# A fused audio tower on one core: token rows stored in expert order, and the shared expert taken out of the tile loop into a stage of its own

## The chip, the cores and the metric

The kernel runs on one core of one Trainium2 chip. A core has five engines that run side by side: TensorE (PE; its weight loads are shown as PEld), VectorE (DVE), ScalarE (ACT), GpSimd (POOL) and SyncE (SP). SP, ACT and POOL can start DMA transfers; 16 DMA engines carry them. The metric is the device time of one execution in microseconds (us), median of several.

## The reference

```python
def reference(x, ...):                         # x: 64 x 375 x 128, f32
    h = _L0_tok_ref(x, ...)                    # four tanh layers each way, mean of 5, pooled by 2 -> 64 x 187 x 128
    h = h + _L0_attn_ref(_layernorm(h), Q, V)  # 8 heads, softmax over 187 tokens
    h = h + _L0_ffn_ref(_layernorm(h), ...)

def _L0_ffn_ref(x, gate_w, w1, w2, w3, sw1, sw2):
    logits = xf @ gate_w.T                     # 8 experts, D = 128, I = 512
    wts, idx = jax.lax.top_k(logits, 1)
    wts = jax.nn.softmax(wts, axis=-1)         # one expert: its weight is 1
    comb = jnp.einsum('nke,nk->ne', jax.nn.one_hot(idx, E), wts)
    h = silu(einsum('nd,eid->nei', xf, w1)) * einsum('nd,eid->nei', xf, w3)
    y = jnp.einsum('nei,edi->nd', h * comb[:, :, None], w2)
    y = y + gelu(xf @ sw1.T) @ sw2.T           # the shared expert, for every token
    return y.reshape(x.shape)
```

Everything is f32. Each of the 11,968 tokens goes through one of eight routed experts and through the shared expert.

## The kernel before

The first phase works on pairs of sequences (32 pairs, 384 columns each with padding). Its loop has one iteration for each pair, cut in 12 steps, and each iteration works on five pairs at once: the tanh layers of pair a, queries and layernorm of b, scores and softmax of c, the rest of the attention and the second layernorm of d, and gate, ranks and places of e. Each engine runs its own program in a fixed order, written out by hand in `step`, and waits on semaphores. Iterations 32 and 33 are the drain, in which only d and e are left.

For pair d the rows (normalised row and residual side by side, 1 KB) go to `row_store` in DRAM with five DMAs of SP (L323). For pair e POOL scatters the token numbers, 4 bytes each, into a sorted list `lists` with three indirect DMAs (L459).

The second phase takes the tokens in 101 tiles of 128, sorted by expert (VectorE computes a table: the place in the list of each tile, and its expert). For tile t:

- SP loads the 128 token numbers (L337), and the tile's w1 and w3 (2 x 256 KB, L344) into one of four slots, as soon as the slot's last reader is done;
- POOL gathers the 128 rows from `row_store` (L474) and, at the end, scatters the 128 results to the output (L481);
- TensorE transposes the tile (L1059), multiplies by w1 and w3 (`up`, L1071, 8 matmuls of 128x128), by the shared expert's sw1 (L1080, 4), by sw2 (L1092, 4) and by the expert's w2 (L1096, 4); it works ahead, so that `up` of tile t+1 stands before the last multiplications of t;
- ScalarE does the copy of the transposed tile (L566), the tanh of silu (L573) and the shared expert's gelu (L579); VectorE multiplies (L833, L838) and adds the residual (L846).

One f32 matmul of 128 columns stands in the trace as two MATMUL records. A transposition is one.

## Time and profile before

| | |
|---|---|
| median of 3 runs | 1633.92 us (1633.83 to 1635.95) |
| the profiled execution | 1635.0 us |
| its span, first to last instruction | 1633.3 us |
| TensorE busy / VectorE / ScalarE / GpSimd | 96% / 60% / 53% / 55% of the span |
| TensorE clock granted, mean | 0.985 of full speed |
| DMA | 101.21 MB, mean 62 GB/s |

The span is what the trace shows; the execution's own time is 1.7 us longer. Shares are means over both phases. In the slices of the page TensorE stands at nine tenths nearly everywhere except in the first slice and in two of the 40 slices near 1140 us, between the two phases.

### The profile page before, as it was taken

To read this page: it belongs to the slowest core of one execution; us is meant where nothing else is said; L and a number is where in the kernel's file an instruction comes from. 1 tells how busy PE (TensorE), PEld (TensorE's weight loads), DVE (VectorE), ACT (ScalarE), POOL (GpSimd) and SP (SyncE) were. 2 spreads that over 40 slices of the span, in tenths; PEclk is the share of its full clock that TensorE was granted. 3 is DMA by queue.
4 is the path that set the end of the run, shared out by engine and by line. 5 is a ranking of instruction groups with operands and counts; after the bars stand their busy time and mean duration, and the time that the engine had idled before them with its cause. 6 is when DMAs were issued, how large, how long until landed. Compare 5 with 4: busy or idle time off the path is not lost.

```text
span 1633.3 us, 40824 instructions
## 1 busy us (share of the span) xinstructions
PE 1567.6 (96%) x12077; PEld 1340.0 (82%) x12078; DVE 985.5 (60%) x2782; ACT 857.8 (53%) x2002; POOL 895.4 (55%) x1086
## 2 busy tenths in 40 slices
PE   6999999999999999999999999994699999999997
PEld 2787887877878778887788878883699999999997
DVE  2567777777777777777777777786233333333332
ACT  4566666666666666666666666642223322233331
POOL 6555666656666566665666656633244444444442
PEclk9999999999999999999999999997799999999999
DMA  3001000010010000001000010000455555555541
GB/s 131 11 20 30 20 21 25 23 28 19 19 26 22 28 19 19 25 23 28 19 19 24 23 28 20 11 21 20 138 158 160 159 159 157 157 155 157 156 149 50
DMA packets 75191, 101.21 MB, mean 62 GB/s; under 512 B 27365, under 2 KB 39786, under 8 KB 75008
## 3 DMA queue, kind: packets, MB, share of 16 engines
q1 hardware_dynamic: 63408, 81.78, 17.0%
q0 software_dynamic: 11152, 18.46, 3.7%
q8 instruction: 31, 0.51, 0.2%
q14 instruction: 24, 0.20, 0.1%
q10 hardware_dynamic: 576, 0.27, 0.1%
HBM read 82.24 MB, written 19.68 MB: 62 GB/s over the span
## 4 chain that ended last, share of the span: by engine, by line
PE 93%; DVE 2%; DMA 1%; POOL 1%; issue 1%; ACT 0%; SPq 0%; POOLq 0%; DVEq 0%; ACTq 0%
PE side_ps L869 21%; PE score_ps L930 14%; PE side_ps L899 7%; PE bank L1071 6%; PE score_ps L1071 6%; PE bank L1092 6%; PE bank L1080 6%; PE bank L1096 6%; PE bank L949 5%; PE side_ps L901 3%; PE bank L962 3%; PE bank L950 2%; PE bank L966 2%; PE bank L874 2%; PE side_ps L874 1%; PE side_ps L909 1%
## 5 line engine op out<-in xcount | busy, mean ns | idle before, releaser
L406 POOL TENSOR_TENSOR sq<-xl 128x374 f32<-128x374 f32 x256 | 206.4, 810 | 231.4 <-ACT xl L508 228.2
L543 ACT ACTIVATE prob<-score_ps,neg_max 128x187 f32<-128x187 f32 x756 | 272.5, 414 | 65.5 <-DVE neg_max L734 62.9
L930 PE MATMUL score_ps<-xnT,qx 128*128 128x187 f32 x1512 | 304.5, 324 | 0.0
L734 DVE TENSOR_REDUCE neg_max<-score_ps 128x2 f32<-128x374 f32 x378 | 206.5, 546 | 156.6 <-PE score_ps L930 149.3
L930 PEld LDWEIGHTS score_ps<-xnT,qx 128*128 128x128 f32 x1512 | 245.9, 190 | 38.6 <-issue 0.6
L474 POOL DMA_INDIRECT z<-row_store,tile_ids x101 | 103.6, 1026 | 232.8 <-DVE h_raw L846 215.3
L869 PE MATMUL side_ps<-sq,w_out_c 128*128 128x374 f32 x496 | 206.2, 497 | 5.9 <-POOL sq L406 5.1
L446 POOL TENSOR_TENSOR z_sum<-z_sum,z 128x374 f32<-128x374 f32 x192 | 185.4, 979 | 42.4 <-ACT z L508 41.3
L662 DVE COPY qx<-side_ps 128x384 f32<-128x384 f32 x256 | 142.5, 556 | 106.2 <-PE side_ps L901 95.9
L508 ACT ACTIVATE xl<-side_ps,b_in_sb 128x374 f32<-128x374 f32 x248 | 142.1, 573 | 118.6 <-PE side_ps L869 113.7
L508 ACT ACTIVATE z<-side_ps,b_out_sb 128x374 f32<-128x374 f32 x248 | 142.5, 574 | 96.4 <-PE side_ps L869 93.0
L573 ACT ACTIVATE sq<-bank 128x512 f32<-128x512 f32 x101 | 60.3, 597 | 203.8 <-PE bank L1071 203.8
L869 PE MATMUL side_ps<-xl,w_in_sb 128*128 128x374 f32 x372 | 157.9, 506 | 0.3
L899 PE MATMUL side_ps<-xnT,q_sb 128*128 128x256 f32 x512 | 155.5, 385 | 2.5 <-DVE qx L662 2.3
L833 DVE SCALAR_TENSOR_TENSOR sq<-sq,bank 128x512 f32<-128x512 f32 x101 | 69.5, 688 | 135.8 <-ACT sq L573 135.8
L949 PE MATMUL bank<-ident,prob 128*128 128x128 f32 x768 | 146.7, 273 | 0.8 <-ACT prob L543 0.8
L949 PEld LDWEIGHTS bank<-ident,prob 128*128 128x128 f32 x768 | 104.0, 141 | 39.1 <-issue 20.6
L459 POOL DMA_INDIRECT lists<-ids,place_i x96 | 98.1, 1022 | 59.3 <-issue 36.5
L481 POOL DMA_INDIRECT out_rows<-h_raw,tile_ids x101 | 102.8, 1018 | 44.1 <-issue 33.3
L846 DVE TENSOR_TENSOR h_raw<-z,bank 128x128 f32<-128x128 f32 x101 | 29.1, 288 | 158.0 <-PE bank L1096 158.0
L579 ACT ACTIVATE xl<-bank 128x512 f32<-128x512 f32 x101 | 60.3, 597 | 119.8 <-PE bank L1080 119.8
L899 PEld LDWEIGHTS side_ps<-xnT,q_sb 128*128 128x128 f32 x512 | 89.8, 190 | 37.9 <-DVE qx L662 5.3
(149 smaller groups left out, 3205.8 us busy)
## 6 DMA issues: line engine op xcount, KB each, us to landing
up_w<-in_w SPq DMA_DIRECT2D x202, 256.0 KB
xin<-in_xT SPq DMA_DIRECT2D x32, 374.0 KB, 3.0
row_store<-rows SPq DMA_DIRECT2D x64, 128.0 KB
w_sb<-in_w SPq DMA_DIRECT2D x1, 2048.0 KB, 9.7
row_store<-rows SPq DMA_DIRECT2D x32, 64.0 KB
row_store<-rows SPq DMA_DIRECT2D x32, 59.0 KB
tile_ids<-lists SPq DMA_DIRECT2D x101, 0.5 KB
z<-row_store,tile_ids POOLq DMA_INDIRECT x101, 2.8
```

The source lines that it names most:

```text
L406: gp.tensor_tensor(sq[i][:, h, :], xl[i][:, h, :], xl[i][:, h, :], ALU.mult).then_inc(s["squared"], 1)
L446: gp.tensor_tensor(z_sum[:, h, :], left[:, h, :], right[:, h, :], ALU.add)\
L474: gp.indirect_dma_start(got[n % BANKED][:, :], None, row_store, bass.IndirectOffsetOnAxis(ap=tile_ids[n % LISTED][:, :], axis=0), bounds_c ...
L508: act.activation(dst[:, h, :], mix_bank(a, u)[:, 0:FRAMES], ACT.Tanh, bias=bias[:, i:i + 1])\
L543: e = act.activation(prob[hp % 2][:, row, half * SECOND:half * SECOND + TOK], scores_in(c, n)[:, t, :], ACT.Exp, bias=neg_max[:, n % 4, t: ...
L662: dve.tensor_copy(qx[p][:, j // 2, :, HALF * (j % 2):HALF * (j % 2) + HALF], src).then_inc(s["qx_ok"], 1)
L734: dve.tensor_reduce(neg_max[:, n % 4, :], scores_in(c, n), AX.X, ALU.max, negate=True)\
L869: pe.matmul(mix_bank(a, u)[:, 0:FRAMES], w[:, i, :], rhs[:, h, :], start=True, stop=True)\
L899: pe.matmul(out[:, :, main:main + 128], q_sb[:, j, :], xnT[p][:, :].rearrange("p (t n) -> p t n", t=RT)[:, 0::2, :], start=True, stop=True)
L930: v = pe.matmul(out[:, t, :], q, xnT[p][:, half * SECOND:half * SECOND + TOK], start=True, stop=True)
L949: pe.transpose(dst[:, h, 0:128], p[:, h, first:first + 128], ident[:, :])
L1071: m = pe.matmul(up_ps[2 * i + n % 2][:, c * 128:c * 128 + 128], up_w[slot][:, i, c * 128:c * 128 + 128], xgT[n % 2][:, :], start=True, sto ...
```

## The change

- **Sorted stores.** POOL no longer scatters token numbers but whole rows: 528 bytes (the normalised row and the token number) into `sorted_rows`, at the token's place. The residual goes to `h2_store` and the transposed normalised rows to `xn2T_store`, with one DMA each for a pair.
- **A dense stage for the shared expert.** For each of the 32 pairs, `shared_up` (4 matmuls of 384 columns), four gelus of 384 columns, `shared_down` (12 matmuls of 128), and `add_shared`, which adds the result to the pair's residual; POOL scatters the sum to `sorted_y` in expert order (three indirect DMAs, `scatter_y`) and fills the unused places of each expert's region (16 more). Six `up` and five `down` stand in the drain, the others behind it.
- **The tile loop.** SP loads a tile's rows and its base from consecutive rows of `sorted_rows` and `sorted_y` with plain DMAs; the next tile's load of a buffer waits until POOL has copied the tile's token numbers out of it (`tile_ids_ok`). POOL makes that copy and the scatter of the results. ScalarE reads the expert number and starts the two weight loads of tile t+4. TensorE has 8 + 4 matmuls and a transposition for a tile; `y_ps` has two banks.
- The 8 query buffers, one `prob` buffer and the four weight slots share one SBUF tensor (`wide`); the second sequence of a pair starts at column 192 and not 197 everywhere.

```diff
-STAGED = 4
-AHEAD = 5
-TURNS = (TILES - LISTED) // LISTED
+SHARED_UP = ((PAIRS, 0), (PAIRS, 4), (PAIRS, 6), (PAIRS, 8), (PAIRS, 11), (PAIRS + 1, 2))
+SHARED_DOWN = ((PAIRS, 4), (PAIRS, 7), (PAIRS, 9), (PAIRS + 1, 1), (PAIRS + 1, 5))
+ADDED = ((PAIRS, 5), (PAIRS, 8), (PAIRS + 1, 0), (PAIRS + 1, 3))
+SENT = ((PAIRS, 9), (PAIRS, 11), (PAIRS + 1, 2), (PAIRS + 1, 5))
+SLOTS = 4
+XS = 4
+BASES = 4
+FIRST_ROWS = PAIRS - 6
...
+        sh_ps = (score_ps[:, 0:512], score_ps[:, 512:1024], mix_ps, b_ps)
+        ysh_ps = (pT0_ps, pT1_ps)
+        def shared_of(k, c):
+            return pT0_flat[:, (4 * (k % 2) + c) * COLS:(4 * (k % 2) + c + 1) * COLS]
...
-        lists = nc.dram_tensor("lists", ((E + 1) * CAP, 1), I32, kind="Internal").ap()
-        row_store = nc.dram_tensor("row_store", (ROWS, 2 * D), F32, kind="Internal").ap()
+        sorted_rows = nc.dram_tensor("sorted_rows", (E * CAP + 128, IDW), F32, kind="Internal").ap()
+        sorted_y = nc.dram_tensor("sorted_y", (E * CAP + 128, D), F32, kind="Internal").ap()
+        h2_store = nc.dram_tensor("h2_store", (PAIRS * COLS, D), F32, kind="Internal").ap()
+        xn2T_store = nc.dram_tensor("xn2T_store", (PAIRS * 128, COLS), F32, kind="Internal").ap()
...
+            def load_xs(k):
+                if k >= XS:
+                    sp.wait_ge(s["sh_mm"], (k - XS) * NC + NC)
+                sp.wait_ge(s["xn2T_stored"], (k + 1) * 16)
+                sp.dma_start(xs[k % XS], xn2T_store[k * 128:k * 128 + 128, :]).then_inc(xs_in[k % XS], 16)
+            def load_base(k):
+                if k >= BASES:
+                    sp.wait_ge(y_scattered[k % BASES], k // BASES * RT * 16)
+                sp.wait_ge(s["h2_stored"], (k + 1) * 16)
+                sp.dma_start(base[k % BASES], h2_store[k * COLS:(k + 1) * COLS, :].rearrange("(t p) x -> p t x", t=RT))\
+                  .then_inc(base_in[k % BASES], 16)
+            def load_rows(t, n):
+                place_t = sp.value_load(tab_row[0:1, bass.ds(t, 1)], min_val=0, max_val=E * REGION)
+                sp.dma_start(got[n % BANKED], sorted_rows[bass.ds(place_t * 128, 128), :]).then_inc(got_in[n % BANKED], 16)
+                return place_t
+            def load_y(place_t, n):
+                sp.dma_start(y_base[n % BANKED], sorted_y[bass.ds(place_t * 128, 128), :]).then_inc(y_in[n % BANKED], 16)
...
-                    wait(sp, s["xn2_ok"], d * RT + RT)
-                    for t, lo, hi, at in ((0, 0, 128, 0), (1, 0, 64, 128), (1, 64, SECOND - 128, HALF + TOK),
-                                          (1, SECOND - 128, 128, HALF), (2, 0, 128, 256 - SECOND + HALF)):
-                        sp.dma_start(row_store[bass.ds(d * COLS + at, hi - lo), :], rows[lo:hi, t, :])\
-                          .then_inc(s["rows_stored"], 16)
+                    wait(sp, s["h2_ok"], d * 2 + 2)
+                    sp.dma_start(h2_store[bass.ds(d * COLS, COLS), :].rearrange("(t p) x -> p t x", t=RT), h2[1 - par])\
+                      .then_inc(s["h2_stored"], 16)
+                    wait(sp, s["xn2T_ok"], d + 1)
...
+            for k in range(PAIRS):
+                if 2 <= k < PAIRS - XS:
+                    load_xs(k + XS)
+                if 2 <= k < PAIRS - 2:
+                    load_base(k + 2)
+                if k == FIRST_ROWS:
+                    sp.wait_ge(s["dummy_rows"], 16)
+                    sp.wait_ge(s["dummy_y"], 16)
+                    for par in range(2):
+                        sp.wait_ge(scattered[par], 8 * PAIRS * RT)
+                    sp.wait_ge(s["padded"], 16 * E)
+                    sp.wait_ge(s["table_ok"], 4)
+                    first = [load_rows(t, t) for t in range(BANKED)]
+            for slot in y_scattered:
+                sp.wait_ge(slot, 16 * PAIRS // BASES * RT)
+            sp.wait_ge(s["y_padded"], 16 * E)
+            for t in range(BANKED):
+                load_y(first[t], t)
+            def more_rows(t, n, turn):
+                if has(t + BANKED):
+                    wait(sp, s["tile_ids_ok"], t + 1)
+                    load_y(load_rows(t + BANKED, n), n)
+            tiles(sp, more_rows)
 
             for par in range(2):
...
+            def scatter_y(k):
+                gp.wait_ge(s["place_kept"], k + 1)
+                gp.wait_ge(s["base_ok"], k + 1)
+                for t in range(RT):
+                    gp.indirect_dma_start(sorted_y,
+                                          bass.IndirectOffsetOnAxis(ap=place_all[:, k * RT + t:k * RT + t + 1], axis=0),
+                                          base[k % BASES][:, t, :], None, bounds_check=E * CAP - 1,
+                                          oob_is_err=False).then_inc(y_scattered[k % BASES], 16)
...
-                            gp.indirect_dma_start(lists, bass.IndirectOffsetOnAxis(ap=place_i[:, t:t + 1], axis=0),
-                                                  ids[:, t:t + 1], None, bounds_check=E * CAP - 1,
-                                                  oob_is_err=False).then_inc(s["scattered"], 16)
+                            gp.indirect_dma_start(sorted_rows,
+                                                  bass.IndirectOffsetOnAxis(ap=place_i[par][:, t:t + 1], axis=0),
+                                                  rows[par][:, t, 0:IDW], None, bounds_check=E * CAP - 1,
+                                                  oob_is_err=False).then_inc(scattered[par], 16)
 
...
+            gp.wait_ge(s["pad_ok"], 1)
+            for k in range(len(ADDED), PAIRS):
+                scatter_y(k)
+                for at, pads, cols, landed in ((len(ADDED), sorted_rows, IDW, "padded"),
+                                               (len(ADDED) + E, sorted_y, D, "y_padded")):
+                    if at <= k < at + E:
+                        gp.indirect_dma_start(pads, bass.IndirectOffsetOnAxis(ap=pad_place[:, k - at:k - at + 1], axis=0),
+                                              pad_row[:, 0:cols], None, bounds_check=E * CAP - 1,
...
             def scatter(t, n, turn):
-                gather(t + BANKED, n + BANKED, turn)
+                wait_apart(gp, got_in[n % BANKED], (turn * (LISTED // BANKED) + n // BANKED + 1) * 16, s["filled"])
+                wait_apart(gp, stored[n % 2], (turn * (LISTED // 2) + n // 2) * 16, s["filled"])
                 wait_apart(gp, s["res_ok"], t + 1, s["filled"])
-                gp.indirect_dma_start(out, bass.IndirectOffsetOnAxis(ap=tile_ids[n][:, :], axis=0),
+                gp.tensor_copy(tile_ids[n % 2][:, :], got[n % BANKED][:, D:D + 1]).then_inc(s["tile_ids_ok"], 1)
+                wait_apart(gp, s["tile_ids_ok"], t + 1, s["filled"])
+                gp.indirect_dma_start(out, bass.IndirectOffsetOnAxis(ap=tile_ids[n % 2][:, :], axis=0),
                                       res[n % 2][:, :], None, bounds_check=ROWS - 1,
                                       oob_is_err=False).then_inc(stored[n % 2], 16)
...
+            def stage(t, n):
+                if has(t):
+                    w = act.value_load(tab_w[0:1, bass.ds(t, 1)], min_val=0, max_val=(E - 1) * INNER)
+                    for i, w_up in enumerate((w1, w3)):
+                        act.dma_start(up_w[n % SLOTS][:, i, :], w_up[:, bass.ds(w, INNER)]).then_inc(up_in[n % SLOTS], 16)
+            for k in range(PAIRS):
+                if k >= 2:
+                    act.wait_ge(s["ysh_mm"], k - 1)
+                for c in range(NC):
+                    act.wait_ge(s["sh_mm"], k * NC + c + 1)
+                    act.activation(shared_of(k, c), sh_ps[c][:, 0:COLS], ACT.Gelu).then_inc(s["gelu_ok"], 1)
+                if k == FIRST_ROWS:
+                    act.wait_ge(s["score_mm"], PAIRS * STEPS)
+                    act.wait_ge(s["pT_tr"], PAIRS * STEPS)
+                    act.wait_ge(s["table_ok"], 4)
+                    for t in range(SLOTS):
+                        stage(t, t)
...
+                stage(t + SLOTS, n)
...
+            def add_shared(k):
+                y = ysh_ps[k % 2]
+                dve.wait_ge(base_in[k % BASES], (k // BASES + 1) * 16)
+                dve.wait_ge(s["ysh_mm"], k + 1)
+                dve.tensor_tensor(base[k % BASES], base[k % BASES],
+                                  y[:, 0:COLS].rearrange("p (t n) -> p t n", t=RT), ALU.add).then_inc(s["base_ok"], 1)
...
+            def shared_up(k):
+                if k == 0:
+                    pe.wait_ge(s["shared_weights"], 32)
+                    pe.wait_ge(s["exp_ok"], PAIRS * STEPS)
+                pe.wait_ge(xs_in[k % XS], (k // XS + 1) * 16)
+                for c in range(NC):
+                    if k > 0:
+                        pe.wait_ge(s["gelu_ok"], (k - 1) * NC + c + 1)
+                    pe.matmul(sh_ps[c][:, 0:COLS], sw1_sb[:, c * 128:c * 128 + 128], xs[k % XS],
+                              start=True, stop=True).then_inc(s["sh_mm"], 1)
+            def shared_down(k):
+                if k == 0:
+                    pe.wait_ge(s["pTA_ok"], PAIRS * 4)
+                    pe.wait_ge(s["pTB_ok"], PAIRS * 8)
+                elif k >= 2:
+                    pe.wait_ge(s["base_ok"], k - 1)
+                y = ysh_ps[k % 2]
+                for t in range(RT):
+                    for c in range(NC):
+                        if t == 0:
+                            pe.wait_ge(s["gelu_ok"], k * NC + c + 1)
+                        m = pe.matmul(y[:, t * 128:t * 128 + 128],
+                                      shared_of(k, c)[:, t * 128:t * 128 + 128],
+                                      sw2_sb[:, c * 128:c * 128 + 128], start=(c == 0), stop=(c == NC - 1))
+                m.then_inc(s["ysh_mm"], 1)
...
             def step2(t, n, turn):
-                w = expert(t)
                 up(t + 1, n + 1, turn)
-                up_shared(t + 1, n + 1)
+                w = pe.value_load(tab_w[0:1, bass.ds(t, 1)], min_val=0, max_val=(E - 1) * INNER)
                 rows_T(t + 2, n + 2, turn)
-                wait(pe, s["gelu_ok"], t + 1)
-                wait(pe, s["res_ok"], t)
-                for c in range(NC):
-                    pe.matmul(y_ps[:, 0:D], shared[n % 2][:, c * 128:c * 128 + 128],
-                              sw2_sb[:, c * 128:c * 128 + 128], start=(c == 0), stop=False)
+                wait(pe, s["res_ok"], t - 1)
                 wait(pe, s["hid_ok"], t + 1)
                 for c in range(NC):
-                    m = pe.matmul(y_ps[:, 0:D], hidT[n % 2][:, c * 128:c * 128 + 128],
-                                  w2_sb[:, bass.ds(w + c * 128, 128)], start=False, stop=(c == NC - 1))
+                    m = pe.matmul(y_ps[n % 2][:, 0:D], hidT[n % 2][:, c * 128:c * 128 + 128],
+                                  w2_sb[:, bass.ds(w + c * 128, 128)], start=(c == 0), stop=(c == NC - 1))
                 m.then_inc(s["down_mm"], 1)
 
             rows_T(0, 0, 0)
+            shared_down(PAIRS - 2)
+            rows_T(1, 1, 0)
+            shared_down(PAIRS - 1)
+            pe.wait_ge(s["expert_weights"], 16)
+            pe.wait_ge(s["table_ok"], 4)
             up(0, 0, 0)
-            up_shared(0, 0)
-            rows_T(1, 1, 0)
             tiles(pe, step2)
 
 

...
```

TensorE at the end of the drain, before: the last head transposition, the transposition of the normalised rows of the last pair, and its gate.

```order
L986 MATMUL bank<-chosen,ones 128x8 x3
L874 MATMUL bank<-ident,oT 128x128 [waits oT_ok,next_ok]
L874 MATMUL bank<-ident,oT 128x128 x2
L874 MATMUL bank<-ident,rows 128x128 [waits xn2_ok]
L874 MATMUL bank<-ident,rows 128x128 x2
L1041 MATMUL bank<-gate_sb,xn2T 128x8 [waits xn2T_ok]
L1041 MATMUL bank<-gate_sb,xn2T 128x8 x2
```

The same place now; L1115 is `shared_up` (sh_ps lies in score_ps and side_ps), L1130 is `shared_down`.

```order
L990 MATMUL bank<-ident,oT 128x128 [waits oT_ok,next_ok]
L990 MATMUL bank<-ident,oT 128x128 x2
L1130 MATMUL bank<-sw_sb,pT 128x128 [waits gelu_ok] x4
L1130 MATMUL bank<-sw_sb,pT 128x128 x8
L1115 MATMUL score_ps<-sq,sw_sb 128x384 [waits gelu_ok,xs_in3]
L1115 MATMUL score_ps<-sq,sw_sb 128x384 [waits gelu_ok]
L1115 MATMUL side_ps<-sq,sw_sb 128x384 [waits gelu_ok] x2
L1130 MATMUL bank<-sw_sb,pT 128x128 [waits gelu_ok,base_ok]
L1130 MATMUL bank<-sw_sb,pT 128x128 [waits gelu_ok] x3
L1130 MATMUL bank<-sw_sb,pT 128x128 x8
L990 MATMUL bank<-ident,rows 128x128 [waits xn2_ok]
L990 MATMUL bank<-ident,rows 128x128 x2
```

Two `down` and, between them, one `up` stand now between the last head transposition (L990 on oT) and the transposition of the rows (L990 on rows).

TensorE in the tile loop, before; L1071 is `up`, L1080 and L1092 are the shared expert, L1096 is `down`.

```order
L1071 MATMUL bank<-xn,up_w 128x128 [waits up_in0,hid_ok,xgT_ok]
L1071 MATMUL bank<-xn,up_w 128x128 x3
L1071 MATMUL score_ps<-xn,up_w 128x128 x4
L1080 MATMUL bank<-xn,sw_sb 128x128 [waits gelu_ok]
L1080 MATMUL bank<-xn,sw_sb 128x128 x3
L1092 MATMUL bank<-sw_sb,xl 128x128 [waits res_ok,gelu_ok]
L1092 MATMUL bank<-sw_sb,xl 128x128 x3
L1096 ISA [waits hid_ok]
L1096 MATMUL bank<-w_sb,sq 128x128
```

The same place now; `wide` holds the weight slots, L1223 is `up`, L1207 transposes a tile's rows, L1235 is `down`.

```order
L1223 MATMUL bank<-xn,wide 128x128 [waits up_in0,hid_ok,xgT_ok]
L1223 MATMUL bank<-xn,wide 128x128 x3
L1223 MATMUL score_ps<-xn,wide 128x128 x4
L1230 TENSOR_LOAD tab_w
L1230 ISA x2
L1207 MATMUL bank<-ident,z 128x128 [waits xgT_ok,got_in1]
L1235 ISA [waits hid_ok,res_ok]
L1235 MATMUL side_ps<-w_sb,sq 128x128
```

The eight shared matmuls have left the loop, and the transposition, which waits for the tile's rows (`got_in`), stands between `up` of the next tile and `down`.

## Rows read from the trace of the kernel before

**Rows 1.** Windows by stage: length, busy us (instructions) by engine, PE clock, DMA share, GB/s.
```profile
60.00:1080.00 1020.00, 1018.43 (x7425) 817.60 (x7424) 755.30 (x2256) 671.83 (x1593) 633.56 (x798) 1.00 0.08 22
...
1115.00:1156.00 41.00, 7.57 (x79) 5.73 (x77) 16.66 (x78) 1.60 (x4) 9.27 (x14) 0.60 0.14 36
1156.00:1161.00 5.00, 4.41 (x19) 4.15 (x20) 0.77 (x2) 2.11 (x3) 1.87 (x2) 0.50 0.80 229
1161.00:1623.00 462.00, 460.71 (x4124) 460.15 (x4122) 166.97 (x301) 136.91 (x302) 202.39 (x198) 1.00 0.50 151
```
**Rows 2.** Timeline, TensorE in one tile of the second phase: start, us, what.
```profile
1400.77 1.06 PE L1071 MATMUL bank<-xn,up_w 128*128 128x128 f32 x8
...
1401.67 1.06 PE L1071 MATMUL score_ps<-xn,up_w 128*128 128x128 f32 x8
...
1402.56 1.06 PE L1080 MATMUL bank<-xn,sw_sb 128*128 128x128 f32 x8
...
1403.45 0.27 PE L1059 MATMUL side_ps<-ident,z 128*128 128x128 f32 x1
...
1403.56 1.06 PE L1092 MATMUL bank<-sw_sb,xl 128*128 128x128 f32 x8
...
1405.35 0.83 PE L1071 MATMUL bank<-xn,up_w 128*128 128x128 f32 x6
```
**Rows 3.** The same timeline, the other engines in that tile.
```profile
1401.87 0.60 ACT L573 ACTIVATE sq<-bank 128x512 f32<-128x512 f32 x1 [2.02 <-PE bank L1071]
1402.19 1.03 POOL L474 DMA_INDIRECT z<-row_store,tile_ids  x1 [2.22 <-DVE h_raw L846]
...
1402.50 0.69 DVE L833 SCALAR_TENSOR_TENSOR sq<-sq,bank 128x512 f32<-128x512 f32 x1 [1.17 <-ACT sq L573]
...
1403.39 0.69 DVE L838 SCALAR_TENSOR_TENSOR sq<-sq,score_ps 128x512 f32<-128x512 f32 x1 [0.20 <-DVE sq L833]
...
1403.52 1.02 POOL L481 DMA_INDIRECT out_rows<-h_raw,tile_ids  x1 [0.31 <-issue]
...
1403.59 0.81 SPq L344 DMA_DIRECT2D up_w<-in_w  x2
...
1404.15 0.27 ACT L566 ACTIVATE xn<-side_ps 128x128 f32<-128x128 f32 x1
...
1405.62 0.29 DVE L846 TENSOR_TENSOR h_raw<-z,bank 128x128 f32<-128x128 f32 x1 [1.55 <-PE bank L1096]
```
**Rows 4.** Timeline of the drain: last exp, a scatter of POOL, a transposition.
```profile
1115.26 0.72 ACT L543 ACTIVATE prob<-side_ps,neg_max 128x187 f32<-128x187 f32 x2 [0.26 <-DVE neg_max L734]
...
1128.22 0.97 POOL L459 DMA_INDIRECT lists<-ids,place_i  x1 [0.30 <-issue]
...
1131.42 0.90 PE L874 MATMUL bank<-ident,rows 128*128 128x128 f32 x3 [6.24 <-DVE rows L775]
```
**Rows 5.** Chain that ended last, between the phases: start, us, what.
```profile
1140.91 8.13 DMA lists<-ids,place_i
...
1150.08 2.00 DMA tile_ids<-lists
...
1152.99 3.09 DMA z<-row_store,tile_ids
```
**Rows 6.** Timeline, TensorE in the first phase.
```profile
611.04 0.80 PE L869 MATMUL side_ps<-xl,w_in_sb 128*128 128x374 f32 x2
611.67 0.59 PE L899 MATMUL side_ps<-xnT,q_sb 128*128 128x256 f32 x2
```
**Rows 7.** DMA view, whole span (gather: us to landing); then 1401.25 to 1403.25 alone.
```profile
z<-row_store,tile_ids POOLq DMA_INDIRECT x101, 2.8
...
q0 software_dynamic: 32, 0.07, 8.4%
```
**Rows 8.** Chain that ended last, the end of TensorE's work.
```profile
1622.14 0.91 PE bank L1096 x8
```

More of the change, by code:

```diff
@@ L61 @@
 CAP_TILES = -(-TOKENS // 128)
[L62 removed]
+REGION = CAP_TILES + 1
+CAP = REGION * 128
+IDW = D + 4
 TILES = (TOKENS + E * 127) // 128
@@ L144, in tower @@
         gate_sb = sb("gate_sb", [128, E])
-        up_w = [sb(f"up_w{i}", [128, 2, INNER]) for i in range(STAGED)]
+        wide = sb("wide", [128, 2 * E * INNER])
+        up_w = [wide[:, i * 2 * INNER:(i + 1) * 2 * INNER].rearrange("p (i n) -> p i n", i=2) for i in range(SLOTS)]
         w2_sb = sb("w2_sb", [128, E * INNER])
@@ L174, in tower @@
         xnT = [sb(f"xnT{i}", [128, COLS]) for i in range(2)]
-        qx = [sb(f"qx{i}", [128, HEADS // 2, 2, COLS]) for i in range(2)]
+        QX = HEADS * COLS
+        qx = [wide[:, i * QX:i * QX + QX].rearrange("p (h b n) -> p h b n", h=HEADS // 2, b=2) for i in range(2)]
         xv = [sb(f"xv{i}", [128, 2, HEADS, VW]) for i in range(2)]
@@ L179, in tower @@
         neg_max = sb("neg_max", [128, 4, 2])
-        prob = [sb(f"prob{i}", [128, 3, COLS]) for i in range(2)]
+        prob = [wide[:, 2 * QX:2 * QX + 3 * COLS].rearrange("p (r n) -> p r n", r=3),
+                sb("prob1", [128, 3, COLS])]
         pT0 = sb("pT0", [128, HEADS, 2, HALF])
+        pT0_flat = pT0[:, :, :, :].rearrange("p h b n -> p (h b n)")
         pT1 = sb("pT1", [128, HEADS, HALF])
@@ L187, in tower @@
         attn = sb("attn", [128, RT * 4, HD])
-        rows = sb("rows", [128, RT, 2 * D])
+        rows = [sb(f"rows{i}", [128, RT, IDW + D]) for i in range(2)]
+        h2 = [r[:, :, IDW:IDW + D] for r in rows]
+        pad_row = sb("pad_row", [128, IDW])
         st2 = sb("st2", [128, RT, 6])
@@ L352, in _ @@
[L352 to L365 removed]
+                if isinstance(it, int) and it == PAIRS:
+                    sp.wait_ge(s["hT_tr"], PAIRS)
+                    sp.wait_ge(s["xv_mm"], PAIRS)
+                    sp.wait_ge(s["score_mm"], PAIRS * STEPS)
+                    for k in range(2):
+                        load_base(k + 2)
+                        load_xs(k + XS)
@@ L411, in step @@
                     i, m = divmod(n, 3)
+                    if isinstance(it, int) and (it, n) in SENT:
+                        scatter_y(SENT.index((it, n)))
                     if runs(a) and m == 0:
@@ L598, in _ @@
             dve.memset(pooled[:, :], 0.0)
+            for r in rows:
+                dve.memset(r[:, :, D:IDW], 0.0)
             for p in range(2):
@@ L643, in merge @@
                 if g == 0:
-                    wait(dve, s["rows_stored"], pair * 80)
-                dve.tensor_tensor(rows[:, :, D + 64 * g:D + 64 * g + 64],
+                    wait(dve, s["h2_stored"], (pair - 1) * 16)
+                dve.tensor_tensor(h2[p][:, :, 64 * g:64 * g + 64],
                                   h_res[p][:, :, 64 * g:64 * g + 64],
@@ L824, in _ @@
                    .then_inc(s["table_ok"], 1)
+            for k in range(len(ADDED) + 1, PAIRS - 1):
+                add_shared(k)
             def hidden(t, n):
```

228 lines of the change are left out of this document (110 added, 118 removed).

## The prediction

> **What bounds the kernel now.** I read the windows by stage first. From 60 to 1080 us TensorE is busy for 1018.4 of 1020 us at full clock, and from 1161 to 1623 us for 460.7 of 462 us [rows 1]; in both TensorE sets the time, and only its work counts. Between them lie 41 us, 1115 to 1156, with 7.6 us of TensorE work at 0.60 of its clock, and then 5 us at 0.50 [rows 1]. The timeline and the chain of waits tell why: TensorE's last big work ends with the last exp at 1116.0 [rows 4]; the drain is then a chain of short steps, with TensorE idle 6.2 us before one transposition [rows 4]; the last scatter of token numbers needs 8.1 us to land, the first ids 2.0, the first gather 3.1 [rows 5].
>
> The timeline of one tile says what a tile costs: four f32 matmuls take 0.89 to 0.90 us (1400.77 to 1401.67), so one takes 0.223; the transposition takes 0.11 (1403.45 to 1403.56); 20 matmuls and one transposition give 4.57 us, which is the distance of 1400.77 from the next tile's start [rows 2]. A matmul of 374 columns takes 0.63 us (611.04 to 611.67) [rows 6], so one of 384 takes 0.645.
>
> **The TensorE part of the sum.** Removed: 8 matmuls in each of 101 tiles, 101 x 8 x 0.223 = 180 us. Added: per pair 4 x 0.645 + 12 x 0.223 = 2.58 + 2.67 = 5.25 us, 32 pairs = 168 us. Little is won in work; the gain is where the work stands. The dense stage can start at 1116.0 and fills the 41 us in which TensorE waited. The drain's own work is 7.6 us at 0.60 of the clock, 4.5 us at full clock. The `up` and `down` between its steps (2.6 and 2.7 us each) cover each wait of that chain, the longest of which was 6.2 us: between the head transposition and that of the rows now stand two `down` and one `up`, 7.9 us. I add 1.5 us for leftovers. The dense stage ends at 1116.0 + 168 + 4.5 + 1.5 = 1290.
>
> What lies beside it: ScalarE's four gelus, under 0.6 us each by the 512-wide row [rows 3], 2.4 of 5.25 us; VectorE's addition, under 0.7. POOL is nearest: three scatters per pair, and a pad scatter for 16 of the pairs, at 0.97 + 0.30 us each [rows 4]: 5.1 us against 5.25. Four base buffers give it three pairs of slack, so I cost it at nothing. Those scatters carry 512-byte rows and not 4 bytes, but the output scatter does so too and holds POOL for 1.02 us [rows 3]; at 1.33 each POOL would need 5.3 us for 16 pairs and 4.0 for the rest, still hidden. In the first phase SP starts two DMAs in place of five, POOL's three scatters remain, VectorE gets one more operation on 3 columns in 34 us; TensorE is busy there 99.8% [rows 1] and VectorE 74%: nothing, between -1 and +3 us.
>
> **A tile in the new loop.** By TensorE: 12 x 0.223 + 0.11 = 2.78 us. What stood far from the path at 4.57 us is near it at 2.78. Two loops of waits, with `up` of tile t+1 starting at time 0:
>
> The residual addition of tile t (its end called T) comes on VectorE behind the two multiplications of tile t+1. In the rows, `up` starts at 1400.77, the second multiplication ends at 1404.08, 3.3 us later [rows 2, 3]; with the addition's 0.29, T = 3.6 us.
>
> *The scatter loop.* Two result buffers: the addition of t waits for the output scatter of t-2. POOL answers an addition 0.85 us later (1401.34 to 1402.19 [rows 3], the addition one tile before 1405.62 ending at 1401.34); with the new copy of the token numbers, about 1.05. Scatter to landing: the DMA queue of POOL still moved 0.07 MB in 1401.25 to 1403.25, 2.3 to 4.3 us after that scatter's start, 4.57 us before 1403.52 [rows 7, 3]. The gather of twice the bytes lands in 2.8 [rows 7]. I take 4.1, near the upper end, because the weights fill the engines at that time; bounds 2.8 and 5. Two tiles = 1.05 + 4.1 + 0.35 = 5.5, so 2.75 us a tile; at 4.5 it is 2.95, at 5.0 it is 3.2.
>
> *The reload loop.* Four row buffers: rows of t+4 are requested when POOL has copied the numbers of t (T + 0.35). SP needs 0.86 from a semaphore to its DMA when it reads the table (`up` ends 1402.73, DMA 1403.59 [rows 2, 3]). Landing: 2.0 for 0.5 KB on idle engines, 3.1 for a gather with weights on their way [rows 5]; I take 2.8. With 0.1 for TensorE's wait that is 4.1 us from T to the transposition. From the transposition to T of the same tile are 1.0 us (0.11 and `down` 0.89), one tile and 3.6. So three tiles = 4.1 + 1.0 + 3.6 = 8.7, 2.9 us a tile; landing in 2.0 gives 2.63, below TensorE's 2.78, and in 3.8 it gives 3.23.
>
> The DMA engines are busy 0.50 of 4.57 us, 2.3 us a tile [rows 1], and the bytes stay the same (two loads of 67 and 66 KB for a gather of 131). In 2.8 to 2.9 us that is a share of 0.8. Both loops get their transfers through that, so I put a tile at 2.95 us. ScalarE: tanh 0.60, copy 0.27 [rows 3] and the issue; SP's two weight issues took 0.81 us [rows 3] and reading the table 0.7 (of the 0.86 above), together 2.4 us: it fits. Weights are asked for three tiles ahead, 8.3 us.
>
> The Trainium skill (DMA: Bandwidth & Descriptors, Issuing engines are not separate DMA queues) says that transfers from different issuing engines share the same 16 DMA engines and interleave, and that a second issuer only saves issue time. By that rule, moving the weights to ScalarE gives no bandwidth; that would leave the loop between the 2.78 of TensorE and my 2.95 or above.
>
> **Between dense stage and tiles.** After the last `down` (1290): addition 0.8 us, POOL's answer 0.8 and three scatters 3.7, landing some 2 after the last, SP's load of the first bases 2.3: the first result at about +10.0. Only then are the rows of tile 4 asked for: 0.35 + 0.86 + 2.4 = +13.6. TensorE gets there after four `up`, three transpositions and two `down`, 9.2 us: it waits 4.4 us. With the clock at 0.50 after such a gap [rows 1], add 1.5.
>
> **Sum.** 1290 + 13.6 + 96 tiles x 2.95 (283.2) + 5.2 for the last ones + 1.5 = 1593.5. From the last `down` (1623.05 [rows 8]) to the end of the span are 10.25 us, with POOL's copy 10.6: span 1604.1. The profiled execution is 1.7 longer, 1605.8; the median of the runs lies 1.1 below the profiled one: **1605 us**, 29 under 1633.9.
>
> **The rivals.**
> - *TensorE alone sets the tile.* Both loops fit, 2.78 a tile: 96 x 0.17 = 16 less, 1588 us. For it: the scatter loop at 4.1 gives 2.75, and the tile_ids load landed in 2.0 [rows 5]. Against it: that one had the engines to itself. The Trainium skill's price for one DMA (DMA: Bandwidth & Descriptors, Anatomy of one DMA) is 2.0 us and bytes over 436 GB/s, for 67.6 KB 2.16 us; by it this rival would hold, but the gather of 131 KB took 3.1 and 2.8 [rows 5, 7], where it gives 2.3. Chance 0.22.
> - *Slower: the reload under contention.* The rows of t+4 share the engines with 512 KB of weights. From a landing of 3.9 us (or 5.2 for the output scatter) a tile costs 3.27 and more: 96 x 0.32 = 31 more, 1636 us, slower than before. For it: DMA share 0.80 with 3.1 us for a gather already in the 5 us after 1156 [rows 1, 5]. Chance 0.07.
> - *POOL paces the dense stage.* If a 512-byte scatter holds POOL for 1.7 us, a pair costs 6 us: 24 more, 1629. Nothing shows it; 0.05.
> - *Between:* a tile at 3.1 to 3.25 us, 1619 to 1633: 0.10.
>
> **The numbers.** The forecast (2.85 to 3.1 a tile, 1595 to 1619) has 0.56; the rest stands above. Three runs of this kernel differ by 0.13%; 0.2% is what a measurement can tell from no change. Faster by more: 0.92; same: 0.01; slower: 0.07. The range runs from just under the TensorE bound to the middle of the case between: 1585 to 1625.
>
> **What would show it.** Right: TensorE over 95% busy at full clock from 1116 to about 1290; `up` and `down` in the drain with no gap over 2 us; one gap of 3 to 6 us some 10 us behind the dense stage; tiles 2.85 to 3.1 us apart, with TensorE's gaps before the transposition, released by the rows' DMA, or before `down`, released by the addition, itself held by the output scatter. Wrong: `up` waiting for weights, POOL busy without a break in the dense stage and additions waiting for base loads, ScalarE's tanh starting late behind its DMA issues, or a first phase that is longer.

## The result and the profile after

| | before | after |
|---|---|---|
| median | 1634.59 us (1633.83 to 1635.95, 4 runs) | 1676.54 us (1674.53 to 1680.06, 4 runs) |
| ratio, with its 95% interval | | 1.0258 (1.0238 to 1.0278) |
| span of the profiled execution | 1633.3 us | 1672.5 us |
| TensorE busy, matmul records | 1567.6 us, 12,077 | 1593.6 us, 11,485 |
| granted clock, mean | 0.985 | 0.982 |

The changed kernel is slower by 42 us; the forecast was 29 us faster. TensorE has 5% fewer matmul records and is busy for longer. The windows by stage (columns: window and length; then busy us and instructions of PE, PEld, DVE, ACT, POOL; clock; DMA share; GB/s) say where:

```profile
60.00:1080.00 1020.00, 991.41 (x7050) 790.40 (x7050) 720.02 (x2160) 638.61 (x1516) 606.48 (x763) 0.98 0.09 27
1166.00:1339.00 173.00, 172.31 (x1095) 137.88 (x1094) 33.24 (x111) 64.75 (x133) 111.68 (x117) 1.00 0.41 125
1340.00:1355.00 15.00, 9.10 (x82) 8.91 (x80) 6.16 (x11) 2.94 (x6) 6.19 (x8) 0.88 0.38 119
1365.00:1575.00 210.00, 202.94 (x1697) 193.50 (x1696) 109.27 (x204) 59.32 (x136) 79.14 (x136) 1.00 0.77 234
```

The loss is in the first line, in the phase that the forecast left alone. In the same 1020 us TensorE did 7425 matmul records before [rows 1] and does 7050 now: 5% less, about 50 us. The dense stage is as full as it was meant to be. The gap behind it costs 2 us more than planned and the tiles 15. On the timeline (start, duration, what) the dense stage begins at 1165.2 and its last `down` ends where the next `up` starts, 1339.8:

```profile
1165.18 1.53 PE L1115 MATMUL score_ps<-sq,sw_sb 128*128 128x384 f32 x4 [0.87 <-issue]
...
1337.10 2.84 PE L1130 MATMUL bank<-sw_sb,pT 128*128 128x128 f32 x24
1339.78 0.94 PE L1223 MATMUL bank<-xn,wide 128*128 128x128 f32 x7
```

That is 174.6 us; forecast 174, but from 1116.

**What a turn of the first phase loses.** VectorE branches back to its loop's start 12 times; the 11 turns between these branches (two pairs each) are all longer: 252.4 to 1001.3 us before, 252.6 to 1050.6 after, so 68.09 and 72.54 us, 49 us in 11 turns. The waits of VectorE from 60 to 1080 us (us in total, times, longest) have two lines of 4.4 and 4.5 us:

```profile
DVE pT L833 <- PE bank L1066: 29.6, 12, 4.4
DVE pT L833 <- issue: 22.6, 5, 4.5
```

The same view of before has one line for this copy (there L729), with 1.1 us at most:

```profile
DVE pT L729 <- PE bank L950: 2.5, 3, 1.1
```

`pT` of L833 is the first copy of a loop turn. The timeline of VectorE at one such place, then of TensorE (in brackets the idle time ahead of an instruction and what ended it):

```profile
470.51 0.55 DVE L891 COPY xn2T<-bank 128x384 f32<-128x384 f32 x1
475.48 0.56 DVE L833 COPY pT<-bank 128x384 f32<-128x384 f32 x1 [4.42 <-PE bank L1066]
475.95 0.54 DVE L838 TENSOR_REDUCE neg_max<-score_ps 128x2 f32<-128x374 f32 x1
...
474.25 0.27 PE L1066 MATMUL bank<-ident,prob 128*128 128x128 f32 x1
477.01 1.25 PE L1025 MATMUL side_ps<-v_sb,xnT 128*128 128x128 f32 x6 [2.48 <-DVE wide L754]
478.05 1.45 PE L985 MATMUL side_ps<-sq,w_out_c 128*128 128x374 f32 x2
```

L891 is the last copy of a turn, L833 the first of the next. VectorE stands still for 4.4 us between them; the releaser named, TensorE's L1066, is no explanation, since elsewhere the same gap is put down to "issue" (no wait that the profile shows). In the trace of before, 0.55 us of copy follow at once. Then TensorE runs out of work for 2.5 us, and when it goes on, its clock has fallen: the same two matmuls of L985 that took 0.8 us elsewhere take 1.45. The windows behind the gap:

```profile
474.00:476.00 2.00, 0.52 (x5) 0.27 (x3) 0.52 (x2) 0.00 (x0) 0.00 (x0) 1.00 0.00 0
476.00:478.00 2.00, 0.99 (x6) 0.99 (x7) 2.00 (x7) 1.48 (x5) 0.21 (x1) 0.87 0.02 4
478.00:480.00 2.00, 2.00 (x8) 1.32 (x7) 0.93 (x4) 1.09 (x4) 2.00 (x3) 0.50 0.00 0
480.00:482.00 2.00, 2.00 (x10) 1.71 (x10) 0.75 (x5) 0.79 (x3) 0.23 (x1) 0.78 0.28 42
```

At 0.50 (1.2 of 2.4 GHz) for some 3 us TensorE loses about 1.7 us more (what the three lower clocks of these windows lack to 1.00). The turns follow the clock: in three of the 11 it stayed at 1.00 behind the gap, and they have 71.2 to 71.3 us; where it is 0.83 in the mean from 4 to 14 us behind the branch a turn has 72.4 to 72.6, and at 0.66 it has 73.9. So the gap itself costs some 3.2 us a turn, 2.5 of them idle, and the clock up to 2.6 more.

**What VectorE waits for.** The DMA view of 322 to 936 us (9 turns of before, 8.5 of the changed kernel; queue: packets, MB, share) has one line that the same view of before does not have at all:

```profile
q14 instruction: 44, 0.36, 0.2%
```

44 transfers with 0.36 MB are 8 KB each, five in a turn. So an engine fetches instructions again in every turn; before, nothing was fetched in that stretch. On the page the queue moves 0.70 MB in place of 0.20. At the gap shown above VectorE branches back at 470.2 us; one fetch starts 2.2 us ahead of that, and three start 1.0, 3.4 and 5.9 us behind it. The DMA view of 471 to 477 us has these three:

```profile
q14 instruction: 3, 0.02, 1.5%
```

The 4.4 us are in truth two waits: VectorE's instructions, with those that only handle registers, start at 470.5, 473.0, 473.1 and 475.5 us.

In the trace VectorE's loop has 265 instructions a turn after the change and 258 before, and begins at instruction 316 of its program (counted from 0) in place of 309: the change puts 7 more ahead of it and 7 into it. (The expectations count the program as written, 259 and 252 instructions; each of the six index searches of a turn is one there and two in the trace. A loop that they call one of 380 has 386.)

### The profile page after: what moved, and what is told of

Read it like the earlier page. It is cut to its first block and busy times, and to the rows that moved or that the text cites. A ratio compares the mean times of both kernels' runs of the same rounds, so it can differ in the third digit from the quotient of the medians.

```text
span 1672.5 us, 40098 instructions
## 1 busy us (share of the span) xinstructions
PE 1593.6 (95%) x11485; PEld 1312.5 (78%) x11486; DVE 1001.2 (60%) x2852; ACT 868.8 (52%) x2030; POOL 915.5 (55%) x1199
## 5 line engine op out<-in xcount | busy, mean ns | idle before, releaser
L1046 PE MATMUL score_ps<-xnT,wide 128*128 128x187 f32 x1512 | 307.4, 326 | 0.0
L1046 PEld LDWEIGHTS score_ps<-xnT,wide 128*128 128x128 f32 x1512 | 248.6, 192 | 38.6 <-issue 0.6
L985 PE MATMUL side_ps<-sq,w_out_c 128*128 128x374 f32 x496 | 212.9, 512 | 6.6 <-POOL sq L473 5.8
L754 DVE COPY wide<-side_ps 128x384 f32<-128x384 f32 x256 | 142.3, 556 | 106.1 <-PE side_ps L1017 100.6
L621 ACT ACTIVATE wide<-score_ps,neg_max 128x187 f32<-128x187 f32 x378 | 136.6, 416 | 87.0 <-DVE neg_max L838 83.8
L985 PE MATMUL side_ps<-xl,w_in_sb 128*128 128x374 f32 x372 | 158.3, 508 | 0.3
L621 ACT ACTIVATE prob<-score_ps,neg_max 128x187 f32<-128x187 f32 x378 | 136.2, 414 | 25.8 <-DVE neg_max L838 25.6
L537 POOL DMA_INDIRECT sorted_rows<-rows,place_i x96 | 98.9, 1031 | 80.3 <-issue 40.6
L1015 PEld LDWEIGHTS side_ps<-xnT,q_sb 128*128 128x128 f32 x512 | 89.6, 190 | 40.4 <-DVE wide L754 8.9
L596 ACT ACTIVATE pT<-bank 128x384 f32<-128x384 f32 x128 | 62.9, 492 | 94.8 <-PE bank L1066 94.7
L1223 PE MATMUL bank<-xn,wide 128*128 128x128 f32 x808 | 108.2, 277 | 0.0
L1017 PEld LDWEIGHTS side_ps<-xnT,q_sb 128*128 128x128 f32 x512 | 97.3, 190 | 13.2
L1223 PE MATMUL score_ps<-xn,wide 128*128 128x128 f32 x808 | 107.6, 276 | 0.0
```

Source lines behind the costliest of these rows:

```text
L537: gp.indirect_dma_start(sorted_rows, bass.IndirectOffsetOnAxis(ap=place_i[par][:, t:t + 1], axis=0), rows[par][:, t, 0:IDW], None, bounds_ ...
L621: e = act.activation(prob[hp % 2][:, row, half * HALF:half * HALF + TOK], scores_in(c, n)[:, t, :], ACT.Exp, bias=neg_max[:, n % 4, t:t + 1])
L754: dve.tensor_copy(qx[p][:, j // 2, :, HALF * (j % 2):HALF * (j % 2) + HALF], src).then_inc(s["qx_ok"], 1)
L985: pe.matmul(mix_bank(a, u)[:, 0:FRAMES], w[:, i, :], rhs[:, h, :], start=True, stop=True)\
L1015: pe.matmul(out[:, :, main:main + 128], q_sb[:, j, :], xnT[p][:, :].rearrange("p (t n) -> p t n", t=RT)[:, 0::2, :], start=True, stop=True)
L1046: v = pe.matmul(out[:, t, :], q, xnT[p][:, half * HALF:half * HALF + TOK], start=True, stop=True)
```

## The experiments

Theory A: VectorE keeps a few blocks of instructions of 8 KB; the loop now lies across one block more than stays resident. Theory B: the waits and the operation that the change adds to VectorE, or the larger scatters, hold the loop. All kernels of this part differ from before or after in one-element memsets on VectorE alone.

```diff
+        spare = sb("spare", [1, 16])
...
+            for i in range(16):
+                dve.memset(spare[:, i:i + 1], 0.0)
             iterations(dve, step)
```

**Sixteen memsets ahead of the loop, in the changed kernel.**

> The changed kernel with 16 one-element memsets on VectorE ahead of its first-phase loop; nothing else differs. Theory A (VectorE's instructions are fetched again in every turn of its loop, because the loop now lies across one block of instructions more than the engine keeps, and where the loop begins decides it): the turn of two pairs goes back from 72.5 to 68.0 us, the instruction queue shows as few fetches as before the change, the first phase is 49 us shorter, about 1627 us. Theory B (the added waits and the added operation of VectorE, or the scatters of 528-byte rows, hold the loop): the memsets change nothing, 1676 us. The dense stage and the tiles stay as they are in both.

Measured 1626.28 us, ratio to before 0.9948 (0.9931 to 0.9964). Fifty microseconds came back with sixteen idle instructions, and the changed kernel is now 0.5% below before.

**As many instructions as after, in the kernel before** (7 memsets ahead of the loop; 4 and 3 in the two iterations of a turn):

> The kernel before, with 7 one-element memsets on VectorE ahead of its first-phase loop and 7 more in the loop (4 in one pair, 3 in the other): as many instructions, at the same places of the program, as the changed kernel has, and none of its stores. A: the turn becomes 72 to 73 us with a stall of some 4.5 us in it, 11 turns give +49, about 1683 us. B: seven memsets of 0.06 us in 68 us, 1634 to 1635 us.

Measured 1681.20 us, ratio 1.0290 (1.0273 to 1.0307). The whole loss stands in a kernel that has nothing of the change's stores, waits or buffers.

**The same longer loop, begun 20 instructions later:**

> As the kernel before with 7 memsets more in VectorE's loop, but 27 ahead of it in place of 7. A: where the loop begins decides, not its length: turn 68.0 us, 1634 to 1636 us. If the length alone decided (the loop's 259 instructions against 252), it would be slow as its sister with 7, about 1683 us. B: 1634 to 1636 us here and in its sister.

Measured 1635.09 us, ratio 1.0008 (0.9998 to 1.0017). The loop is as long as in the slow sister.

**A shift by 128, and one by 64, in the changed kernel:**

> The changed kernel with 128 one-element memsets on VectorE ahead of its first-phase loop. If blocks are of 128 instructions (the refetches in the loop were of 8,192 bytes, 64 bytes an instruction), a shift by 128 brings the same position within a block back: turn 72.5 us, 1676 us and up to 8 more for the memsets themselves. If blocks are of 256 instructions, the shift is half a block: turn 68.0 us, some 1627 to 1635 us. If it is only a question of having any distance from the prologue, it is fast too.

> The changed kernel with 64 one-element memsets ahead of VectorE's loop. Theory A with blocks of 128 instructions: the loop of 259 lies across three blocks for nearly every start and across four only for a start in the last few places of a block; a shift by 64 is fast, turn 68.3 us, 1626 to 1632 us. With blocks of 64 instructions the shift by 64 would be as slow as that by 128: 1671 us.

Measured 1670.64 us (ratio 1.0225, 1.0204 to 1.0245) and, in two runs, 1626.23 us (0.9924, 0.9904 to 0.9944). The pattern comes back after 128 instructions and not after 64. With 128 the time is 6 us under the 1676 expected at least: its turns take 72.1 us and not 72.5.

**128 more memsets in the loop of before, in its old place:**

> The kernel before with 128 one-element memsets in VectorE's first-phase loop (64 a pair, spread over its 12 steps) and none ahead of it: the loop begins where it did but has 380 instructions. Theory A (what counts is over how many blocks of 128 instructions the loop lies; here it is four wherever it begins): 5 or more fetches a turn, the turn 72 to 74 us, 1680 to 1700 us. If only the place of the loop's start mattered, the fetches stay as before and the memsets (0.06 us each, 7.7 us a turn on an engine busy three quarters) cost a turn 0 to 2 us: 1634 to 1656 us.

Measured 1688.23 us, ratio 1.0298 (1.028 to 1.0315). (Beside this kernel, the one with 64 memsets and the last one below, before itself ran at a median of 1638.0 us; their ratios are to that.)

All together; fetches are what the instruction queue q14 shows from 322 to 936 us:

| kernel | loop begins at | length | fetches | turn, us | time, us |
|---|---|---|---|---|---|
| before | 309 | 258 | 0 | 68.1 | 1634.6 |
| before, longer loop | 315 | 265 | 43 | 72.3 | 1681.2 |
| the same, 20 later | 335 | 265 | 0 | 68.1 | 1635.1 |
| before, 128 more in the loop | 309 | 386 | 43 | 73.2 | 1688.2 |
| after | 316 | 265 | 44 | 72.5 | 1676.5 |
| after, 16 memsets ahead | 331 | 265 | 0 | 68.3 | 1626.3 |
| after, 64 memsets ahead | 379 | 265 | 0 | 68.3 | 1626.2 |
| after, 128 memsets ahead | 443 | 265 | 44 | 72.1 | 1670.6 |

With memsets ahead of the loop one waiting instruction falls away there, so the loop moves by one place less than their number. Each slow kernel fetches in its loop and each other one does not. B is out: equal loops with equal work are slow or not by their place alone. The small tile `spare` that these kernels add moves other tiles in SBUF, but it has the same size in the slow and in the fast one of the two longer loops, so it is not the cause either.

That an 8 KB block is 128 instructions is what the shifts say. The traces also show where a block ends, since VectorE waits twice behind the branch: for the block in which the loop begins, and for the next one. The changed kernel with 128 memsets, behind its branch back at 472.4 us:

```profile
472.64 0.55 DVE L892 COPY xn2T<-bank 128x384 f32<-128x384 f32 x1
475.38 0.56 DVE L834 COPY pT<-bank 128x384 f32<-128x384 f32 x1 [2.19 <-issue]
477.67 0.55 DVE L839 TENSOR_REDUCE neg_max<-score_ps 128x2 f32<-128x374 f32 x1 [1.74 <-issue]
```

Here the copy to `pT`, the third instruction of the loop, stands ahead of the second wait; in the changed kernel itself it stands behind it. Counted in the traces, VectorE runs 2 instructions between the two waits when the loop begins at 316, 3 from 315, 3 from 443 and 9 from 309 (the loop of 386). So one block begins at 318 and another at 446, 128 further on. By these borders (318, 446, 574, 702) each slow loop lies across four blocks and each other one across three: 265 instructions from 316 reach 580 and so a fourth block, from 331 they reach 595 and only a third. The fetch 2.2 us ahead of the branch back falls where VectorE enters that fourth block. Only three and four blocks were run; that three is what the engine keeps is my reading of the table.

The Trainium skill (Runtime: NRT & Kernel Launch, Instruction fetch mechanics) says that a taken branch to a target outside the resident pages forces a fetch before execution goes on. By that rule the stall stands at the branch back, and the trace agrees: 4.4 us between the last copy of a turn and the first of the next. The same section gives blocks of 16 KiB with 256 instructions; by that, a shift by 128 would have been half a block and free, and the measured 1670.6 us, the 8 KB transfers and the distance of the two borders decide against it here.

**What sets a tile.** The tiles of the changed kernel come 3.07 us apart, not 2.95, and TensorE waits for rows in some of them. Four kernels on the base with 16 memsets (1626.3 us). First, more result buffers (with as many semaphores and token-number buffers):

```diff
-        res = [h_raw[:, i, :] for i in range(2)]
+        res = [h_raw[:, 0, :], h_raw[:, 1, :], h_raw[:, 2, :], h_res[0][:, 0, :]]
...
-                wait(dve, stored[n % 2], (turn * (LISTED // 2) + n // 2) * 16)
+                wait(dve, stored[n % 4], (turn * (LISTED // 4) + n // 4) * 16)
```

> The changed kernel with 16 memsets ahead of VectorE's loop (1626.3 us, tiles 3.07 us apart), and in the tiles four result buffers, four semaphores and four token-number buffers in place of two: the addition of tile t waits for the output scatter of t-4, not t-2. If the scatter loop sets the tile (two tiles for POOL's answer 1.3 and a landing of 3.1 to 4.1), the tile falls to 2.8 to 2.9 us and the time by 15 to 25 us. If the reload loop sets it (POOL's copy 0.3 + 0.2 behind the addition, SP 0.86, landing 3.0, then 4.7 to the next addition of the same buffer: 9.05 in three tiles, 3.02), nothing changes: 1625 to 1627 us.

Measured 1626.07 us: no change. The scatter loop does not set the tile. Second, the rows asked for early (`ids_copy` waits for a tile's rows and copies their token numbers out):

```diff
             def scatter(t, n, turn):        # POOL
+                ids_copy(t + 1, n + 1, turn)
-                wait_apart(gp, s["res_ok"], t + 1, s["filled"])
-                gp.tensor_copy(tile_ids[n % 2][:, :], got[n % BANKED][:, D:D + 1])...
                 wait_apart(gp, s["tile_ids_ok"], t + 1, s["filled"])
+                wait_apart(gp, s["res_ok"], t + 1, s["filled"])
...
             def more_rows(t, n, turn):      # SP
-                    load_y(load_rows(t + BANKED, n), n)
+                    wait_apart(sp, s["x_tr"], t + 1, s["filled"])
+                    load_rows(t + BANKED, n)
+                if has(t - 1 + BANKED) and not (isinstance(t, int) and t == 0):
+                    wait_apart(sp, s["res_ok"], t, s["filled"])
+                    y = sp.value_load(tab_row[0:1, bass.ds(t - 1 + BANKED, 1)], ...)
+                    load_y(y, n - 1 + BANKED)
```

> The same base. POOL copies the token numbers of tile t+1 ahead of the output scatter of tile t, without waiting for an addition, and SP asks for the rows of tile t+4 behind that copy and the transposition of tile t; only the bases of tile t+4 still wait for the addition of tile t. If the reload loop sets the tile, the rows come over 2 us earlier, TensorE's wait for them goes, the tile falls from 3.07 to 2.8 to 2.9 us, and the gap behind the dense stage shrinks by some 2 us: 1598 to 1612 us. If the scatter loop sets it, the tile stays at 3.07 and only the gap moves: 1623 to 1626 us. If the DMA engines' bandwidth sets it (share 0.76), the rows land later instead and the time stays too.

Measured 1596.58 us, ratio to before 0.9770 (0.9754 to 0.9786), the best of all. Windows of the base and then of this kernel:

```profile
1365.00:1575.00 210.00, 205.71 (x1718) 196.28 (x1717) 111.45 (x207) 60.10 (x138) 80.10 (x137) 1.00 0.78 237
```
```profile
1365.00:1575.00 210.00, 210.00 (x1884) 210.00 (x1884) 118.94 (x226) 66.03 (x152) 88.88 (x151) 1.00 0.83 259
```

With TensorE busy for 210.00 of 210 us the tile is at TensorE's bound, 2.79 us by its transpositions (1320.53 and 1323.32). The DMA share of 0.83 is no bound. One part of the expectation missed: the gap behind the dense stage hardly shrank. The transposition of tile 4 comes 14.9 us after the last `down` (15.5 in the base), since SP asks for its rows only behind the first bases, which wait for the last scatters of the dense stage.

The two edits together:

> The two edits of its sisters together (four result buffers, rows asked for early). Reload loop: as with the early rows alone, at most a few us better where the scatter loop (2.4 us a tile by landings of 3.1) is late now and then: 1595 to 1610 us. If bandwidth sets the tile: 1623 to 1627 us.

Measured 1597.28 us, the same as with early rows alone. And half the weights:

> The same base, where each tile loads only the first of its two up matrices (256 KB of 512 KB), the other half of the slot keeps what it held: left out is half of the weights' bytes. If traffic of the weights lengthens the landing of the rows (3.0 us against 2.0 for small loads on idle engines), the landing falls to 2.2 to 2.5 us and the reload loop to 2.8 us a tile: about 1600 us. If the landing of 67 KB is what a transfer needs by itself, it stays near 2.9 and the tile at 3.0: 1618 to 1626 us.

One run, 1600.2 us; the kernel leaves out the loads of w3, and only its time and its landings are used. The DMA view of 1365 to 1575 us of the base, then of this kernel (median us to landing at the end):

```profile
z<-sorted_rows SPq DMA_DIRECT2D x69, 66.0 KB, 2.9
z<-sorted_y SPq DMA_DIRECT2D x69, 64.0 KB, 2.7
out_rows<-h_raw,tile_ids POOLq DMA_INDIRECT x69, 3.1
```
```profile
z<-sorted_rows SPq DMA_DIRECT2D x76, 66.0 KB, 2.0
z<-sorted_y SPq DMA_DIRECT2D x75, 64.0 KB, 1.9
out_rows<-h_raw,tile_ids POOLq DMA_INDIRECT x76, 2.6
```

The traffic of the weights adds 0.9 us to the landing of 66 KB. Without it the loop of the reload fits under TensorE's bound (76 tiles in the window in place of 69).

**Who asks for the weights** (base: rows asked for early):

> The kernel with the rows asked for early (1596.6 us, tiles 2.78 us apart), but SyncE and not ScalarE asks for each tile's up weights, as in the kernel before, when the tile four before has done its up matmuls. If the engine that issues does not matter (the queues share the same DMA engines), 1596 to 1598 us. If SyncE's own time sets the tile (three table reads of 0.7 us and four DMA issues of 0.33 to 0.4 us a tile are 3.4 to 3.7 us), the tiles come 3.4 to 3.7 us apart and the time is 1655 to 1685 us.

Measured 1739.94 us, ratio 1.062 (1.0602 to 1.0637). The mechanism is the second one, its size was estimated too low: the tile is 4.26 us ((1737.0 - 1594.2) / 97 more than 2.79). SP's own timeline:

```profile
1418.78 0.81 SPq L431 DMA_DIRECT2D wide<-in_w  x2
1420.56 0.33 SPq L362 DMA_DIRECT2D z<-sorted_rows  x1
1421.73 0.33 SPq L367 DMA_DIRECT2D z<-sorted_y  x1
1423.04 0.82 SPq L431 DMA_DIRECT2D wide<-in_w  x2
```

Between the issues lie 0.97, 0.84 and 0.98 us in which SP reads the table, more than the 0.7 each that I took; with the issues they make 4.26 us. Many tiles are 4.24 to 4.28 us apart and none before the last ones is less; some have a wait in it (4.66 us from 1401.12 to 1405.78). So this is SP's own time. The prediction cites a rule (the Trainium skill, DMA: Bandwidth & Descriptors, Issuing engines are not separate DMA queues) that a second issuer saves only issue time. The run agrees in kind, but by its size the saving is not small here: the weights' two issues take 0.81 us a tile and the table read ahead of them about 1 us, and SP, whose two other reads and issues take 2.48 us (0.84 + 0.98 + 0.33 + 0.33), has no room for them in 2.79. They cost 143 us in all.

## Why the prediction was wrong

**The step that failed** is the one on the first phase, "nothing, between -1 and +3 us". It measured +49 us (the dense stage begins at 1165.2 and not at 1116.0), and a longer first phase is among the signs of being wrong that the prediction names. It counted what each engine does in the loop and found work hidden behind TensorE; it did not count where the loop of a program lies and how long it is. The page of before gave no hint of a stall, as the loop then ran with no fetch from 322 to 936 us; only the place decides, and no row of before shows how near the next border is. None of the rivals had it: the one on the slow side (rows landing late in the tiles, 1636 us) is another mechanism, and 1676.5 lies outside the range of 1585 to 1625. With the place mended by 16 memsets, the kernel takes 1626.3 us; the other terms are read off that kernel and the changed one.

**The dense stage.** 168 + 4.5 + 1.5 = 174 us forecast, 174.6 measured in both. In the base with 16 memsets it begins at 1120.0 and not at 1116.0; 2.5 of these 4 us are the 11 turns of 68.31 in place of 68.09 us, and 1.6 stand ahead of the first branch back (254.0 and 252.4). TensorE does not wait in the loop, and what makes the turn 0.2 us longer stays open. POOL did not pace the stage, as costed.

**The gap behind it.** Forecast +13.6 us from the last `down` to the transposition of tile 4, with TensorE waiting 4.4; measured:

```profile
1350.18 1.93 SPq L366 DMA_DIRECT2D z<-sorted_y  x4
1352.07 0.29 DVE L961 TENSOR_TENSOR h_raw<-z,bank 128x128 f32<-128x128 f32 x1 [7.30 <-DMA z<-sorted_y]
...
1355.34 0.47 PE L1207 MATMUL bank<-ident,z 128*128 128x128 f32 x1 [6.24 <-DMA z<-sorted_rows]
1355.60 2.00 PE L1235 MATMUL bank<-w_sb,sq 128*128 x8
```

1355.34 is 15.6 us behind 1339.78, and the first addition comes after 12.3 us where I had 10.0. TensorE waits 6.2 us. The chain is the one described; its scatters and loads were sized 2 us too short. The clock falls as taken, the next `down` has 2.00 us for the 0.89 of full clock, but it costs more than the 1.5 us of the sum: the next transposition comes at 1360.81, 5.47 us later where full clock gives 2.79.

**The tile.** Forecast 2.95 us, measured 3.07. The loop is the one named first for the forecast, the reload; more result buffers changed nothing, an earlier reload took it away. A mis-sized term is the landing: 2.8 us taken, a median of 2.9 to 3.0 measured in the base (2.7 to 3.3). The price from the Trainium skill that the prediction gives there, 2.16 us (DMA: Bandwidth & Descriptors, Anatomy of one DMA), is stated on its page for DMAs of GpSimd; these loads are SP's, and took 2.0 us with half the weights and 2.9 with all. At one tile of the changed kernel:

```profile
1474.92 0.29 DVE L961 TENSOR_TENSOR h_raw<-z,side_ps 128x128 f32<-128x128 f32 x1
1475.34 0.19 POOL L559 CAST tile_ids<-z 128x1 int32<-128x1 f32 x1 [0.86 <-DVE h_raw L961]
1476.35 0.33 SPq L361 DMA_DIRECT2D z<-sorted_rows  x1
...
1479.66 0.29 PE L1207 MATMUL bank<-ident,z 128*128 128x128 f32 x1
```

From the addition's end (1475.21) to the transposition that uses the buffer next are 4.45 us, where the forecast has 4.1 (TensorE comes to it without a wait, so it is an upper bound here); POOL's copy and SP's answer (1.14 together) came as costed. The rest lies in the stretch from the start of `up` to the addition: 3.74 (1474.80 to 1478.54) for 3.6. Landings of the output scatter were taken at 4.1 us and are 3.2. Over the tiles, from the transposition of tile 4 to the last `down`, the changed kernel takes 304.8 us for the 289.9 forecast.

**The tail.** 10.6 us forecast, 12.4 measured (12.2 in the base): the last `down` stands ahead of an addition that itself waits for an output scatter.

**The sum again,** for the base with 16 memsets: 1604.1 + 4.6 (dense stage ends at 1294.6, not at 1290) + 1.9 (gap) + 13.5 (tiles) + 1.6 (tail) = 1625.7, its span. For the changed kernel: 1604.1 + 49.2 (first phase) + 0.6 (dense stage) + 2.0 (gap) + 14.9 (tiles) + 1.8 (tail) = 1672.6, and its span is 1672.5.

## What to carry to other kernels

Before a forecast, count the instructions of each engine's program loops: here a loop of 265 instructions on VectorE made the kernel 4.5 us a turn longer or not, by a few instructions ahead of it, and one of 386 did so too. The sign in a profile is an instruction queue that moves data while a loop is running, and an engine idle with the releaser "issue" at the first instruction of a turn; a few idle instructions ahead of the loop tell in one run whether it is that. And where a buffer's reload waits for the end of a chain, ask what part of the buffer is really still in use: taking the tile's number out one tile earlier was worth 30 us, while two more result buffers were worth none.
